# Moving each expert's last products behind the next expert's first block

**Profiler page.** One profiled execution on the slowest core, in us unless ns is written; L12 is line 12 of the kernel. 1 busy time (PEld: TensorE's weight loads), 2 busy tenths in 40 slices (PEclk: granted clock), 3 DMA queues, 4 the chain that ended last, 5 costly groups with the idle time before them and its releaser, 6 DMA issues. The chain is left out here.

```text
span 1018.6 us, 32836 instructions
## 1 busy us (share of the span) xinstructions
PE 860.8 (85%) x13726; PEld 720.8 (71%) x13726; DVE 584.2 (57%) x1534; ACT 437.7 (43%) x936; POOL 390.8 (38%) x399
## 2 busy tenths in 40 slices
PE   6899962599980899999999999999999895579997
PEld 5577651588870688888878788888788775456776
DVE  7678762365433366665655647566466563536554
ACT  5456432145321655465454555645545442222221
POOL 5247685044326534554355544466233231000000
PEclk9799976799995899999999999999999999669999
DMA  9501004533202000001000000000000000000000
GB/s 303 164 9 40 32 20 170 142 114 113 78 19 72 14 11 4 24 3 44 3 3 24 3 23 24 4 6 4 3 3 4 3 4 2 0 1 22 21 21 21
DMA packets 47872, 40.10 MB, mean 39 GB/s; under 512 B 3537, under 2 KB 42720, under 8 KB 47344
## 3 DMA queue, kind: packets, MB, share of 16 engines
q1 hardware_dynamic: 44256, 32.84, 10.6%
q0 software_dynamic: 3328, 5.16, 1.6%
q10 hardware_dynamic: 144, 0.02, 0.0%
HBM read 23.90 MB, written 15.84 MB: 39 GB/s over the span
## 5 line engine op out<-in xcount | busy, mean ns | idle before, releaser
L1782 POOL TENSOR_TENSOR sb_a_qr<-sb_h,sb_a_csq 128x512 f32<-128x512 f32 x64 | 80.6, 1282 | 129.5 <-PE psum L1381 129.4
L1307 PE MATMUL psum<-sb_wkv,sb_a_hs 128*128 128x512 f32 x384 | 122.3, 426 | 2.1 <-DVE sb_a_kb L1661 1.2
L1782 POOL TENSOR_TENSOR sb_a_qr<-sb_a_qp,sb_a_csq 128x512 f32<-128x512 f32 (+1 forms) x64 | 71.8, 1145 | 132.9 <-PE psum L1381 132.9
L1689 DVE TENSOR_TENSOR sb_a_mid<-psum,sb_a_state 128x130 f32<-128x130 f32 x112 | 47.4, 423 | 71.6 <-PE psum L1405 71.6
L1540 ACT ACTIVATE sb_a_vr<-sb_a_va,sb_consts 128x520 f32<-128x520 f32 x128 | 86.5, 726 | 4.4 <-DVE sb_a_va L1668 3.7
L1861 PE MATMUL psum<-sb_m_hs,sb_wgus 128*128 128x512 f32 x240 | 69.9, 439 | 11.1 <-DVE sb_m_hd L1956 7.2
L1076 POOL DMA_INDIRECT chosen<-sb_m_h3t,sb_e_row x40 | 42.2, 1055 | 94.3 <-ACTq L1161 84.6
L274 POOL DMA_INDIRECT disp<-sb_h,sb_slot x64 | 64.9, 1015 | 25.0 <-issue 17.1
L1432 PEld LDWEIGHTS psum<-sb_a_wo,sb_a_ot 128*128 128x128 f32 x512 | 59.6, 192 | 19.1 <-ACT sb_a_ot L1527 19.0
L1405 PE MATMUL psum<-sb_a_vr,sb_a_kb 64*64 64x130 f32 x1920 | 71.9, 277 | 1.4 <-issue 1.4
L1307 PEld LDWEIGHTS psum<-sb_wkv,sb_a_hs 128*128 128x128 f32 x384 | 62.5, 189 | 14.7 <-issue 2.8
(11 more groups left out here) (261 smaller groups left out, 1989.4 us busy)
## 6 DMA issues: line engine op xcount, KB each, us to landing
sb_e_w<-in_w SPq DMA_DIRECT2D x24, 256.0 KB
chosen<-sb_empty SPq DMA_DIRECT2D x8, 512.0 KB, 6.5
sb_a_g<-chosen SPq DMA_DIRECT2D x14, 256.0 KB, 3.7
disp<-sb_empty SPq DMA_DIRECT2D x4, 650.0 KB, 9.6
sb_e_x<-disp SPq DMA_DIRECT2D x8, 325.0 KB
sb_a_wo<-in_wo SPq DMA_DIRECT2D x4, 512.0 KB, 7.3
out<-sb_x SPq DMA_DIRECT2D x8, 256.0 KB, 2.3
sb_x<-in_x SPq DMA_DIRECT2D x3, 512.0 KB, 7.8
```

What stands on the lines that cost most here:

```text
L1307: ins = pe.matmul(self.bank[0], hs[:, part, at:at + P], self.Wkv[ws][:, h, w], start=(k == 0), stop=(k == 2))
L1689: ins = v.tensor_tensor(part(mid), first, part(state), ALU.add)
L1782: ins = g.tensor_tensor(self.Qr[i % 2][:, k, :, t], qp, rows(self.csQ[:, k, c * P + t.start:(c + 1) * P], PH), ALU.mult)
```

**Timings so far.**

| what | before |
|---|---|
| time, median of 3 runs | 1020.62 us (1015.96 to 1021.95) |
| profiled execution: its time | 1019.89 us |
| profiled execution: its span | 1018.6 us |
| TensorE busy, matmuls | 860.8 us (85%) |
| VectorE busy | 584.2 us (57%) |
| ScalarE busy | 437.7 us (43%) |
| GpSimd busy | 390.8 us (38%) |
| last products (L1115), 320 matmuls | from 200.1 to 304.6 us |
| next matmul after them (L1443) | at 328.29 us |

**Reference program.**

```python
capacity = int(T / E * CAP_F)            # T = 4096, E = 8, CAP_F = 1.25: 640
flat_idx = jnp.where(valid, jnp.arange(E)[None, :] * capacity + slot, E * capacity)
src = jnp.broadcast_to(xt[:, None, :], (T, E, d)).reshape(-1, d)
buf = jnp.zeros((E * capacity + 1, d)).at[flat_idx.reshape(-1)].set(src)
disp = buf[:-1].reshape(E, capacity, d)                          # d = 128
h = jax.nn.silu(jnp.einsum('ecd,edh->ech', disp, W1)) * jnp.einsum('ecd,edh->ech', disp, W2)   # h: 512
out = jnp.einsum('ech,ehd->ecd', h, W3)
out_flat = jnp.concatenate([out.reshape(E * capacity, d), jnp.zeros((1, d))], axis=0)
sel = jnp.take_along_axis(out_flat[flat_idx], top_i[:, :, None], axis=1)
y = (jax.nn.softmax(top_v, axis=-1)[:, :, None] * sel).sum(axis=1)
```

**Modification.** An expert's last products move: they are issued after the first block of the next expert, and ScalarE's copies with them. The turning of the next slots and their conversion move from the end of an expert to its block 1 (block 2 in expert 0). The hidden tiles get a fifth home, used in rotation. The last expert's five tiles go to five different PSUM banks, and each is counted, copied and sent singly; the first loads of layer 1 no longer wait for the last of these sends. Layer 1's gated bias and its first two gated output weights are made on GpSimd between the sends of experts 1, 3 and 5 rather than at the start of layer 1. Two load semaphores become one, and the order of the pieces of layer 1's weights that are split goes with it. The diff moves the calls of `slots_vector` and does not touch the function itself:

The diff:

```diff
@@ -1018,8 +1018,9 @@
         self.to = sb("e_to", [P, 2, ST])
         self.xeT = sb("e_xt", [P, 2, 2, CAP], F32R)
         self.ews = sb("e_ws", [P, 2, 2, 2, H0], F32R)
-        self.ehs = sb("e_hs", [P, NB, CAP])
+        self.ehs = sb("e_hs", [P, NB + 1, CAP])
         self.esg = sb("e_sg", [P, CAP])
+        self.gbo1 = self.rowsb[:, 0:B * D].rearrange("p (b d) -> p b d", b=B)
 
     def experts_sync(self):
         sp, S, io = self.sp, self.S, self.io
@@ -1043,8 +1044,8 @@
             load_weights(e)
             load_down(e)
         sp.dma_start(self.raw_kv[:], io["wkv1"]).then_inc(S["dma_wkv1"], 16)
-        sp.dma_start(self.raw_gu[:], io["wgu"]).then_inc(S["dma_wgu"], 16)
-        sp.dma_start(self.raw_q[:].rearrange("p h d -> p (h d)"), io["wq1"]).then_inc(S["dma_wq1"], 16)
+        sp.dma_start(self.raw_gu[:], io["wgu"]).then_inc(S["dma_wq_gu"], 16)
+        sp.dma_start(self.raw_q[:].rearrange("p h d -> p (h d)"), io["wq1"]).then_inc(S["dma_wq_gu"], 16)
         self.load_wo(0)
         self.load_wo(1)
         sp.dma_start(self.csQ[:].rearrange("p k t -> p (k t)"), io["csq"].to_broadcast([P, 2 * T])
@@ -1071,11 +1072,18 @@
         g.wait_ge(S["dma_zeroed"], 2 * B * 16)
         for e in range(E0):
             g.wait_ge(S["e_row"], e + 1)
-            g.wait_ge(S["e_y"], e + 1)
             for a in range(ST):
+                g.wait_ge(S["e_y"], e + 1 + (a if e == E0 - 1 else 0))
+                done = "dma_e_y_last" if (e, a) == (E0 - 1, ST - 1) else f"dma_e_y{e % 2}"
                 g.indirect_dma_start(out=self.chosen, out_offset=bass.IndirectOffsetOnAxis(
                     ap=self.row[:, e % 2, a:a + 1], axis=0), in_=self.ey[:, e % 2, a, :], in_offset=None,
-                    bounds_check=2 * NT * P - 1, oob_is_err=False).then_inc(S[f"dma_e_y{e % 2}"], 16)
+                    bounds_check=2 * NT * P - 1, oob_is_err=False).then_inc(S[done], 16)
+            if e == 1:
+                g.wait_ge(S["dma_rows1"], 16)
+                g.tensor_tensor(self.gbo1, rows(self.c["bo1"], B), self.gate[1, 2][:], ALU.mult
+                                ).then_inc(S["c_setup"], 1)
+            if e in (3, 5):
+                self.gate_out((e - 3) // 2)
 
     def slots_tensor(self, e):
         pe, S, bank, i = self.pe, self.S, self.bank, e % 2
@@ -1094,6 +1102,10 @@
             i = e % 2
             pe.wait_ge(S["e_xT"], e + 1)
             for m in range(NB):
+                if e and m == 1:
+                    self.down_tensor0(e - 1)
+                if m == self.slots_at(e) and e + 1 < E0:
+                    self.slots_tensor(e + 1)
                 pe.wait_ge(S["e_ws"], NB * e + m + 1)
                 for half in range(2):
                     j = (e * NB + m) * 2 + half
@@ -1104,17 +1116,33 @@
                             ins = pe.matmul(bank[2 * half + w][:, 0:HC], self.ews[:, i, wp, w, m * P:(m + 1) * P],
                                             self.xeT[:, i, xp, cols], start=(n == 0), stop=(n == 2))
                         ins.then_inc(S[name], 1)
-            if e + 1 < E0:
-                self.slots_tensor(e + 1)
-            pe.wait_ge(S["e_h"], 2 * NB * (e + 1))
-            pe.wait_ge(S[f"dma_e_w3_{i}"], 16 * (e // 2 + 1))
-            pe.wait_ge(S["e_y"], e)
-            for a in range(ST):
-                bk, col = (4, a) if a < 4 else (5, 0)
-                for m in range(NB):
-                    ins = pe.matmul(bank[bk][:, col * P:(col + 1) * P], self.ehs[:, m, a * P:(a + 1) * P],
-                                    self.w3[:, i, m, :], start=(m == 0), stop=(m == NB - 1))
-            ins.then_inc(S["e_down"], 1)
+        self.down_tensor0(E0 - 1)
+
+
+
+
+    def hidden_home(self, e, m):
+        return self.ehs[:, (e * NB + m) % (NB + 1), :]
+
+    def slots_at(self, e):
+
+        return 1 if e else 2
+
+    LAST = (4, 5, 6, 7, 0)
+
+    def down_tensor0(self, e):
+
+        pe, S, bank, i, last = self.pe, self.S, self.bank, e % 2, e == E0 - 1
+        pe.wait_ge(S["e_h"], 2 * NB * (e + 1))
+        pe.wait_ge(S[f"dma_e_w3_{i}"], 16 * (e // 2 + 1))
+        pe.wait_ge(S["e_y"], e)
+        for a in range(ST):
+            bk, col = (self.LAST[a], 0) if last else (4, a) if a < 4 else (5, 0)
+            for m in range(NB):
+                ins = pe.matmul(bank[bk][:, col * P:(col + 1) * P], self.hidden_home(e, m)[:, a * P:(a + 1) * P],
+                                self.w3[:, i, m, :], start=(m == 0), stop=(m == NB - 1))
+            if last or a == ST - 1:
+                ins.then_inc(S["e_down"], 1)
 
     def weights_scalar(self, e, m):
         act, S, i = self.act, self.S, e % 2
@@ -1140,6 +1168,8 @@
         act.activation(self.w0[1][:], self.w0[1][:], ACT.Exp).then_inc(S["r0_top"], 1)
         for e in range(E0):
             for m in range(NB):
+                if e and m == 1:
+                    self.outputs_scalar0(e - 1)
                 for half in range(2):
                     j = (e * NB + m) * 2 + half
                     act.wait_ge(S["e_gate"], j + 1)
@@ -1150,21 +1180,29 @@
                     self.weights_scalar(e + 1, m)
                 if e and m % 2 == 0:
                     for name, hi, raw, _ in split[:1]:
-                        act.wait_ge(S[f"dma_{name}"], 16)
+                        act.wait_ge(S[f"dma_{name}"], 32 if name == "wq_gu" else 16)
                         act.copy(hi, raw).then_inc(S["w_high"], 1)
                     split = split[1:]
-            act.wait_ge(S["e_down"], e + 1)
-            i = e % 2
-            act.wait_ge(S[f"dma_e_y{i}"], 16 * ST * (e // 2))
+        self.outputs_scalar0(E0 - 1)
+
+    def outputs_scalar0(self, e):
+        act, S, bank, i = self.act, self.S, self.bank, e % 2
+        act.wait_ge(S[f"dma_e_y{i}"], 16 * ST * (e // 2))
+        act.wait_ge(S["e_down"], e + 1)
+        if e < E0 - 1:
             act.copy(self.ey[:, i, 0:4, :], bank[4].rearrange("p (a d) -> p a d", d=D))
             act.copy(self.ey[:, i, 4, :], bank[5][:, 0:P])
             act.drain().then_inc(S["e_y"], 1)
+        else:
+            for a in range(ST):
+                act.wait_ge(S["e_down"], e + 1 + a)
+                act.copy(self.ey[:, i, a, :], bank[self.LAST[a]][:, 0:P]).then_inc(S["e_y"], 1)
 
     def l1_split(self):
 
         pieces = []
-        for name, parts, raw in (("wkv1", self.Wkv, self.raw_kv), ("wq1", self.Wq, self.raw_q),
-                                 ("wgu", self.Wgus, self.raw_gu)):
+        for name, parts, raw in (("wkv1", self.Wkv, self.raw_kv), ("wq_gu", self.Wq, self.raw_q),
+                                 ("wq_gu", self.Wgus, self.raw_gu)):
             w = raw.shape[2] // (2 if name == "wkv1" else 1)
             for i in range(2):
                 for at in range(0, raw.shape[2], w):
@@ -1203,14 +1241,16 @@
         v.tensor_tensor(self.w0[1][:], self.w0[1][:], self.w0[0][:], ALU.mult)
         self.slots_vector(0)
         for e in range(E0):
-            v.wait_ge(S["e_down"], e)
             for m in range(NB):
+                v.wait_ge(S["e_down"], e if m else max(0, e - 1))
+                if m == self.slots_at(e) and e + 1 < E0:
+                    self.slots_vector(e + 1)
                 for half in range(2):
                     j = (e * NB + m) * 2 + half
                     cols = slice(half * HC, (half + 1) * HC)
                     v.wait_ge(S["e_sg"], j + 1)
                     v.wait_ge(S["e_up"], j + 1)
-                    v.tensor_tensor(self.ehs[:, m, cols], bank[2 * half + 1][:, 0:HC], self.esg[:, cols], ALU.mult
+                    v.tensor_tensor(self.hidden_home(e, m)[:, cols], bank[2 * half + 1][:, 0:HC], self.esg[:, cols], ALU.mult
                                     ).then_inc(S["e_h"], 1)
                 if e + 1 < E0:
                     self.weights_vector(e + 1, m)
@@ -1219,8 +1259,6 @@
                         v.wait_ge(S["w_high"], i + 1)
                         v.tensor_tensor(low, raw, hi.bitcast(F32), ALU.subtract)
                     split = split[1:]
-            if e + 1 < E0:
-                self.slots_vector(e + 1)
 
 
 
@@ -1243,7 +1281,6 @@
         self.phase()
         twice = lambda name, shape, dt=F32, count=2: [sb(f"a_{name}{i}", shape, dt) for i in range(count)]
         self.G1 = self.h3T[:, 2048:2048 + 2 * G4 * D].rearrange("p (k a d) -> p k a d", k=2, d=D)
-        self.gbo1 = self.rowsb[:, 0:B * D].rearrange("p (b d) -> p b d", b=B)
         self.state = twice("state", [P, PH, 2, DH + 1], F32, 3)
         self.mid = sb("a_mid", [P, PH, 2, DH + 1])
         room = self.H2[:].rearrange("p n d -> p (n d)")[:, 0:NH // 2 * G4 * P]
@@ -1268,9 +1305,11 @@
 
         sp, S, io = self.sp, self.S, self.io
         rows_of = self.chosen.rearrange("(k n p) d -> p k n d", k=2, p=P)
-        for i in range(2):
-            sp.wait_ge(S[f"dma_e_y{i}"], 16 * ST * E0 // 2)
+        sp.wait_ge(S["dma_e_y0"], 16 * ST * E0 // 2)
+        sp.wait_ge(S["dma_e_y1"], 16 * (ST * E0 // 2 - 1))
         for m in range(NGRP):
```

(8 more changed lines are left out.)

**Predicted.** TensorE was taken to set the pace in layer 0's eight experts, working 12.89 us of each 14.00 us period. Stops +35 us less 2, low clock +12 and the end -8 gave +37 us: 1058 us, range 1040 to 1076.

**After the run.** The kernel now needs 4.2% more time.

The changed kernel takes 1062.52 us (median of 10 runs, 1058.29 to 1064.58) against 1019.35 us for the kernel before (10 runs beside them): the ratio is 1.0423, with a 95% interval from 1.0403 to 1.0443. It is slower by 43.2 us. The profiled execution has a span of 1058.2 us. TensorE's matmuls are busy for 868.8 us instead of 860.8, and its share of the span falls from 85% to 82%.

The account below looks back on a forecast made before the run.

Parts of the forecast that it names:

- they had landed long ago: Row cast, old order: the sends it waits for had landed long before, so it ran with no idle time.
- Stop of TensorE: Experts 1 to 6, after transposes and one block: TensorE idles 7.0 us instead of 1.1 each, +35 us in all.
- 2.6 us of work behind the products' end: Experts 1 to 6: TensorE has transposes and one block, 2.6 us, while sends, cast and hidden tile take 9.6 us.
- The gaps of 1.1 us per expert that the new order could fill: Layer 0's experts: last products behind the next expert's first block can fill TensorE's idle 1.1 us per 14.00 us period.
- the two experts without the wait: Layer 0's two experts outside 1 to 6: together 2 us less.
- if the wait did not hold: Row cast not held by the sends' landing: only 1.1 us gaps and tail count, 1004 us; faster by over 1%: 0.05.
- Low clock: TensorE after each stop in experts 1 to 6: about 2 us of low clock each, +12 us.
- End of the experts: Layer 0's end: single sends start under the last products and two gatings leave GpSimd's way, -8 us.

**Why the prediction was right, and where its terms were off.**

**The cause.** The change is slower because VectorE's cast of the next expert's row numbers waits for sends that the new order issues only just before it. Only two buffers hold row numbers, so the cast for expert e + 1 must wait until the sends of expert e - 1 have landed. In the old order GpSimd was through with the last of them 2.3 to 4.3 us before the cast, and the cast waited once, for 0.2 us. The prediction said that they had landed long ago; that is more room than the trace shows, but no term of its sum rests on it. In the new order their products, copies and sends all come right before the cast, and behind the cast stand the hidden tiles that TensorE waits for. Giving the row numbers four buffers, with nothing else moved, brought the time from 1062.5 to 1020.8 us; leaving the two buffers and the wait but moving the cast alone behind the expert's last block brought it to 1019.9 us. The kernel before took 1021.3 us beside these two. In the changed kernel's trace VectorE sat idle before the cast six times, 38.7 us in all, against 0.2 us before the change.

The Trainium skill, Perfetto Trace Analysis, section Optimization Strategy, says that one gap repeating on the engine that should be full can be a sign of too few buffers for the next tile. The trace agrees: six gaps of 7.6 to 8.4 us at the same place of experts 1 to 6, and with two more buffers 1.05 to 1.32 us are left of each. The run with the moved cast adds that the place of the wait can be the cure as well.

**Stop of TensorE, forecast 7.0 us each, +35 us less 2.** The prediction had TensorE stop once in each of experts 1 to 6, behind the transposes and the first block that follow the last products, until the sends had landed and the cast and the next hidden tile were done. The mechanism was right, the size too small. Four stops took 7.59 to 7.66 us and two 8.44. The forecast gave TensorE 2.6 us of work behind the products' end; it had 2.3 (227.03 to 229.33 in expert 2). From the products' end to the first send it took 1.70 us (forecast 1.64), and from there to the cast 7.46 (forecast 7.31). The two long stops are those of the experts in which GpSimd multiplies the gated output weights right behind the sends. In all, idle time in the experts grew by 40.2 us where 33 were forecast.

**The gaps of 1.1 us per expert that the new order could fill.** This is the step that failed. The prediction held that last products moved behind the next expert's first block fill the old order's gap of 1.1 us per expert; it let the two experts without the wait save about as much each, and priced the kernel at 1004 us if the wait did not hold. With the wait taken out by four buffers it took 1020.8 us: the idle time in the experts was 18.3 us, not less than the 11.7 before. In the changed kernel the idle time outside the six stops was 4.5 us, so the sum, which took 8.6 us off the 11.7, came out near; but what the order left uncovered was then part of the stops, so this is no sign that it filled the gaps. The new order puts 2.2 or 2.4 us of conversion on VectorE between the last products and the first hidden tile of block 1, where the old order ran it under the last products. Moving turning and conversion ahead of the products, beside the four buffers, cut the idle time to 7.75 us and the time to 1009.3 us.

**Low clock, forecast 2 us for each stop, +12 us.** TensorE was busy 10.5 us longer for the same 704 matmuls, 1.75 us for each stop, at a granted clock of 0.82 instead of 0.97. With four buffers the clock was 0.97 again and the busy time 100.0 us, as before. The term held, a little high.

**End of the experts, forecast -8 us.** The forecast was for sends that start under the last products and for two gatings moved out of GpSimd's way. From the start of the last products to layer 1's first matmul the trace shows 22.77 us instead of 29.75, a gain of 7.0, of which 6.8 lie ahead of layer 1's first load and so come from the sends; the moved gatings gave at most 0.2 us up to this matmul. With the old order inside the experts and only this end and the moved gatings kept, the kernel took 1015.5 us (ratio 0.9951, 0.9916 to 0.9985), against 1021.3 for the kernel before.

**The sum.** +37 us were forecast, 1058 us with a range of 1040 to 1076; +43.2 were measured, 1062.5 us. The stops and gaps were 7 us too small in it, the clock 1.5 too large and the end 1 too large; the terms as measured (+40.2, +10.5, -7.0) add up to 43.7 us. The two profiled spans differ by 39.6 us only, because in them the experts began 3.2 us earlier after the change than before, and the rest of layer 1 was 1 us shorter; other executions scatter by as much.

**What to carry to other kernels.**

When work is moved behind other work, list every wait for the results of the moved work, also those that the diff does not touch: a wait that cost nearly nothing because its event came just ahead of it (0.2 us in all here) becomes dear when the event moves behind it (38.7 us). On an engine that takes its instructions in order, such a wait holds everything behind it, so either give the waiting buffer more homes or put the waiting instruction where nobody needs what follows. And look at what the moved work had been hiding: here the last products had covered the conversion, and the new order uncovered it: without the wait, TensorE's idle time in the experts was 18.3 us instead of 11.7, and 7.75 once the conversion ran under the products again.

**What the hardware showed that was not expected.**

Two of the six stops were 0.8 us longer. In them a cast of five elements per partition took 1.04 us instead of 0.17 and ended together with a product that GpSimd had begun before it (timeline of the changed kernel):

```profile
324.06 2.36 POOL L1836 TENSOR_TENSOR sb_a_wo<-sb_a_wo,sb_gate 128x1024 f32<-128x1024 f32 x1
325.42 1.04 DVE L1228 CAST sb_e_row<-sb_e_to 128x5 int32<-128x5 f32 x1 [6.29 <-DMA chosen<-sb_m_h3t,sb_e_row]
```

GpSimd's product ends at 326.42, the cast at 326.46. Something like it shows between a send and a small VectorE operation, but not each time. The 128x5 TENSOR_SCALAR ahead of the cast takes 0.16 us where no send runs beside it (all eight in the kernel before). In the changed kernel it begins during a send in experts 1 to 6. In three of them it lasts 0.42 or 0.43 us, until that send's end (first pair: both end at 318.92); in the other three it takes 0.16 us and is through before the send (second pair):

```profile
317.95 0.97 POOL L1078 DMA_INDIRECT chosen<-sb_m_h3t,sb_e_row  x1 [15.57 <-ACTq L1195]
...
318.49 0.43 DVE L1223 TENSOR_SCALAR sb_e_to<-sb_e_x 128x5 f32<-128x5 f32 x1
```

```profile
250.49 1.01 POOL L1078 DMA_INDIRECT chosen<-sb_m_h3t,sb_e_row  x1 [14.38 <-ACTq L1195]
...
251.03 0.16 DVE L1223 TENSOR_SCALAR sb_e_to<-sb_e_x 128x5 f32<-128x5 f32 x1
```

The two kinds alternate from expert to expert, as the two homes of the tiles do. With four row buffers the gaps of TensorE follow the same turn: 1.32 us where the operation took 0.43 us, 1.05 or 1.06 where it took 0.16.

The Trainium skill, SBUF — State Buffer, section Who interferes with whom, says that VectorE shares one pair of ports with GpSimd, that casts and tensor-scalar operations in a two-port mode need it, and that whichever engine came first keeps it for its whole instruction. The product with the cast and the send that ends at 318.92 agree with that. The three operations that a send did not hold agree only if they did not use such a mode; no run here shows which did, or takes GpSimd's work away, so the ports as the cause are not shown.
